# Gate products placed beside the position and content products of a fused vision-transformer kernel

## Chip, cores and metric

One core of a Trainium2 chip runs the whole program in one launch. The metric is the device time in microseconds, the median of three runs.

## The reference

Images are cut into patches and turned into 512-wide tokens (`h`), attended over the 32 images at each patch position with a relative position term, and then sent through a gated mixture of 16 experts. What matters here is the gate, a small product of every token with a 512 x 16 matrix, and the attention scores:

```python
AC = jnp.einsum('ibnd,jbnd->ijbn', q_h + r_w_bias, k_h)             # content scores
BD = _rel_shift(jnp.einsum('ibnd,jnd->ijbn', q_h + r_r_bias, r_k))  # position scores
attn_prob = jax.nn.softmax((AC + BD) * scale, axis=1)
...
logits = xf @ switch_w.T + switch_b                                 # the gate
routes = jnp.argmax(jax.nn.softmax(logits, axis=-1), axis=-1)
```

## The kernel before

The first stage handles 144 tiles of 128 tokens in 48 groups of three, in a loop over groups whose first and last passes are written out; a second stage then runs the experts. Each engine has its own program, and semaphores order them. Dense products use the whole 128 x 128 array and are made in three half-precision parts. Position scores, content scores and the gate are strip products: four matmuls, each with a 128 x 32 stationary operand, write four strips of 32 output partitions. The gate has two parts: part 0 multiplies the turned normalised tokens (`wT_hi`, `wT_lo`), part 1 the turned attention output (`attnT_hi`, `attnT_lo`); their results share the PSUM tile of the position scores, so the next group's position scores wait until VectorE has read the logits out (`take_logits`). TensorE turns the next group's tokens (`turn_u`) in the middle of the current group's output projection (`project`), and VectorE makes their low halves `wT_lo`, which the next group's first query product needs.

Of the kernel before, what the change touches and what calls it, by code (L numbers as in the profile page):

```python
# [19 lines left out]
IMAGES, CHANNELS, SIDE, PATCH = 32, 3, 384, 16  # L20
# [45 lines left out]
def hold_until(eng, waits, passed):  # L66


    for sem, value in waits:
        if not isinstance(value, int) or value > 0:  # L70
            eng.wait_ge(sem, value)  # L71
            eng.sem_inc(passed, 1)  # L72
# [253 lines left out]
def tower(nc, io, sb):  # L326

    ctx = ExitStack()
    with ctx:
# [83 lines left out]

            return (bd_ps if c < 2 else turn_ps)[:, c % 2, 0:GTOK]

        gate_ps = bd_ps[:, :, 0:TPG * IMAGES]

        @block.tensor
        def _(pe):
# [33 lines left out]
            def query_key(g, e):  # L453

                if e == 0:
                    pe.wait_ge(s["w_los"], DC * g + DC)
                if e >= 2:
                    pe.wait_ge(s["qk_ready"], 2 * DC * g + e - 1)
                for c in range(DC):
                    cols = slice(e * P, (e + 1) * P)  # L460
                    last = three(turn_ps[:, e % 2, 0:GTOK], sb["qkv_hi"][:, c, cols], sb["qkv_lo"][:, c, cols],
                                 wT_hi[:, c, :], wT_lo[:, c, :], c == 0, c == DC - 1)
                last.then_inc(s["qk_mm"], 1)

            def expert_peaks():

                pe.wait_ge(s["expert_peaked"], 1)
                pe.transpose(turn_ps[0:EXPERTS, 0, 0:P], expert_peak[:], ident[:]).then_inc(s["expert_peaks_mm"], 1)
                pe.wait_ge(s["expert_peaked"], 3)
                pe.matmul(turn_ps[:, 1, 0:EXPERTS], sb["ones"][0:EXPERTS, :], peak_diag[:], start=True, stop=True).then_inc(s["expert_peaks_mm"], 1)  # L470

            def gate(g, part):

                x_hi, x_lo = ((wT_hi, wT_lo), (attnT_hi, attnT_lo))[part]
                for c in range(DC):
                    for half in (x_hi, x_lo):
                        for q in range(QUADS):
                            rows = slice(q * IMAGES, (q + 1) * IMAGES)
                            last = pe.matmul(gate_ps[rows, part, :], sb["gate_w"][:, part, c, :, :].rearrange("p a e -> p (a e)"),
                                             half[:, c, :].rearrange("p (t k) -> p t k", t=TPG)[:, :, rows],  # L480
                                             start=c == 0 and half is x_hi, stop=c == DC - 1 and half is x_lo)
                if part == 1:
                    last.then_inc(s["gate_mm"], 1)

            def position_scores(g, bank):

                if bank == 0:
                    hold_until(pe, [(s["qk_ready"], 2 * DC * g + DC),
                                    (s["logits_read"], g)], pe_passed)
                for t in range(TPG):  # L490
                    for n in (2 * bank, 2 * bank + 1):
                        at = (t * 2 + n % 2) * 2 * IMAGES
                        for q in range(QUADS):
                            toks = slice(t * P + q * IMAGES, t * P + (q + 1) * IMAGES)
                            last = pe.matmul(bd_ps[q * IMAGES:(q + 1) * IMAGES, bank, at:at + 2 * IMAGES], qT[:, n, toks],
                                             sb["rk"][:, n, :, :].rearrange("p a r -> p (a r)"), start=True, stop=True)
                last.then_inc(s["bd_mm"], 1)

            def values(g, tiles):

                for t in tiles:
                    if t == 0:
                        wait(pe, s["h2_ready"], TPG * g)
                    elif t == 2:
                        pe.wait_ge(s["v_ready"], TPG * g + 1)
                    for c in range(DC):
                        cols = slice(t * P, (t + 1) * P)
                        last = three(wide_ps[:, t % 2, :], wT_hi[:, c, cols], wT_lo[:, c, cols],
                                     sb["qkv_hi"][:, c, 2 * D:], sb["qkv_lo"][:, c, 2 * D:], c == 0, c == DC - 1)
                    last.then_inc(s["v_mm"], 1)  # L510

            def content_scores(g, bank):

                if bank == 0:
                    pe.wait_ge(s["qk_ready"], 2 * DC * g + 2 * DC)
                for t in range(TPG):
                    for n in (2 * bank, 2 * bank + 1):
                        at = (t * 2 + n % 2) * 2 * IMAGES
                        for q in range(QUADS):
                            toks = slice(t * P + q * IMAGES, t * P + (q + 1) * IMAGES)  # L520
                            last = pe.matmul(ac_ps[q * IMAGES:(q + 1) * IMAGES, bank, at:at + 2 * IMAGES]
                                             .rearrange("p (a j) -> p a j", a=2), qT[:, n, toks], kT[:, n, :, toks],
                                             start=True, stop=True)
                last.then_inc(s["ac_mm"], 1)
# [35 lines left out]
            def step(i, first, last):  # L560

                for e in range(DC + 1):
                    query_key(i, e)
                position_scores(i, 0)
                position_scores(i, 1)
                query_key(i, DC + 1)
                query_key(i, DC + 2)
                query_key(i, DC + 3)
                values(i, (0,))
                content_scores(i, 0)  # L570
                content_scores(i, 1)
                values(i, (1, 2))
                if not last:
                    tokenize(i + 1, False, (0, 1))
                attend(i)
                if not last:
                    tokenize(i + 1, False, (2,))
                project(i, last, (0, 1))
                gate(i, 0)
                if not last:  # L580
                    turn_u(i + 1, False)
                project(i, last, (2,))
                gate(i, 1)

            tokenize(0, True, (0, 1, 2))
            turn_u(0, True)
# [1 line left out]
            with pe.Fori(1, GROUPS - 1) as i:  # L588
                step(i, False, False)
            step(GROUPS - 1, False, True)  # L590
            expert_peaks()


# [92 lines left out]
        def _(dve):  # L686
# [52 lines left out]
            def take_logits(g):  # L739

                dve.wait_ge(s["gate_mm"], g + 1)
                wait(dve, s["logits_added"], 2 * g)
                dve.transpose(halves[:], gate_ps.rearrange("p w (t b) -> p w t b", t=TPG)).then_inc(s["logits_read"], 1)
# [48 lines left out]
            def position_scores(g):  # L792

                wait(dve, s["sum_ready"], g)
                for bank in range(2):
                    dve.wait_ge(s["bd_mm"], 2 * g + bank + 1)
                    ins = dve.tensor_add(bd[:].rearrange("p r (b t h) -> p b t h r", b=2, t=TPG)[:, bank],
                                         bd_ps[:, bank, 0:GTOK].rearrange("p (t h r) -> p t h r", t=TPG, h=PAIRS),
                                         sb["bd_const"][:, 2 * bank:2 * bank + 2, :, :].rearrange("p n a r -> p (n a) r")
                                         .unsqueeze(1).broadcast_to([P, TPG, PAIRS, IMAGES]))  # L800
                ins.then_inc(s["bd_ready"], 1)
# [48 lines left out]
                        dve.bn_aggr(mv2[:, t, :], stats2[:, t, :]).then_inc(s["stats2_ready"], 1)  # L850

            def step(i, first, last):
                if not first:
                    take_logits(i - 1)
                piece_peak(i)
                if not last:
                    patches_lo(i + 1, 0)
                position_scores(i)
                if not last:
                    patches_lo(i + 1, 1)  # L860
                if not first:
                    gate_logits(i - 1)
                if not last:
                    patches_lo(i + 1, 2)
                if not first:
                    gate_choice(i - 1)
                scores_max(i)
                probabilities(i)
                turn_probs(i)
                if not first:  # L870
                    rank(i - 1)
                if not last:
                    tokens(i + 1, 0)
                    tokens(i + 1, 1)
                attention_lo(i)
                if not last:
                    tokens(i + 1, 2)
                residual(i, (0, 1))
                if not last:
                    activations_lo(i + 1)  # L880
                residual(i, (2,))
# [657 lines left out]
```

## Time and profile before

| what | value |
|---|---|
| time, median of 3 runs | 3230.47 us (3230.06 to 3232.12) |
| the profiled execution: its own time / its span | 3234.36 us / 3232.5 us |
| TensorE busy | 3117.9 us, 96% of the span |
| VectorE busy | 1994.5 us, 62% |
| ScalarE busy | 1229.7 us, 38% |
| GpSimd busy | 1048.3 us, 32% |
| mean granted TensorE clock | 0.989 |

The span is the profiled execution from first to last instruction. TensorE's busy time counts overlapping matmuls once, and the distance between the starts of matmuls tells what each costs in the stream, since one begins while the one before is still draining. The third number of a timeline row ("0.38") is the length of the row's work, not its distance to the next.

### The profile page before, as it was taken

To read this page: it belongs to the slowest core of one execution; us is meant where nothing else is said; L and a number is where in the kernel's file an instruction comes from. 1 tells how busy PE (TensorE), PEld (TensorE's weight loads), DVE (VectorE), ACT (ScalarE), POOL (GpSimd) and SP (SyncE) were. 2 spreads that over 40 slices of the span, in tenths; PEclk is the share of its full clock that TensorE was granted. 3 is DMA by queue.
4 is the path that set the end of the run, shared out by engine and by line. 5 is a ranking of instruction groups with operands and counts; after the bars stand their busy time and mean duration, and the time that the engine had idled before them with its cause. 6 is when DMAs were issued, how large, how long until landed. Compare 5 with 4: busy or idle time off the path is not lost. (4 is left out here: it accounts for less than half of the span.)

```text
span 3232.5 us, 75912 instructions
## 1 busy us (share of the span) xinstructions
PE 3117.9 (96%) x29424; PEld 1954.9 (60%) x29424; DVE 1994.5 (62%) x3469; ACT 1229.7 (38%) x1915; POOL 1048.3 (32%) x1874
## 2 busy tenths in 40 slices
PE   4999999999999999999999999999999948999998
PEld 4666666666666666666666666666666634555554
DVE  4465656556565656565656565565656576777776
ACT  2434343434444443434343434344444442222221
POOL 1122222222222222232222222222222225777776
PEclk9999999999999999999999999999999979999999
DMA  4122131313131322222231313131313136257222
GB/s 165 64 83 106 68 116 68 106 68 106 68 106 68 106 74 100 82 91 93 81 107 67 116 68 106 68 106 68 106 69 105 61 124 207 61 158 255 69 63 68
DMA packets 148762, 312.55 MB, mean 97 GB/s; under 512 B 37772, under 2 KB 38412, under 8 KB 146160
## 3 DMA queue, kind: packets, MB, share of 16 engines
q1 hardware_dynamic: 109296, 259.40, 22.8%
q0 software_dynamic: 39424, 52.57, 5.1%
q8 instruction: 28, 0.46, 0.1%
q14 instruction: 14, 0.11, 0.0%
HBM read 219.17 MB, written 178.96 MB: 123 GB/s over the span
## 5 line engine op out<-in xcount | busy, mean ns | idle before, releaser
L422 PE MATMUL turn_ps<-wT_hi,qkv_hi_sb 128*128 128x384 f16 x1536 | 502.8, 327 | 3.6 <-DVE wT_lo L736 1.2
L423 PE MATMUL turn_ps<-wT_lo,qkv_hi_sb 128*128 128x384 f16 x1536 | 502.3, 327 | 0.0
L424 PE MATMUL turn_ps<-wT_hi,qkv_lo_sb 128*128 128x384 f16 x1536 | 501.7, 327 | 0.0
L422 PE MATMUL wide_ps<-tok_hi_sb,x_hi 128*128 128x512 f32 x864 | 357.0, 413 | 10.3 <-DVE x_lo L717 10.3
L717 DVE TENSOR_TENSOR x_lo<-x_raw_sb,x_hi 128x768 fp32r<-128x768 f32 x144 | 139.8, 972 | 345.8 <-ACT x_hi L599 345.8
L424 PE MATMUL wide_ps<-tok_hi_sb,x_lo 128*128 128x512 f32 x864 | 342.4, 396 | 0.0
L423 PE MATMUL wide_ps<-tok_lo_sb,x_hi 128*128 128x512 f32 x864 | 342.3, 396 | 0.0
L620 ACT ACTIVATE kT_sb<-turn_ps,qkv_b_sb,down_sb 64x384 f32<-64x384 f32 x384 | 256.2, 667 | 110.7 <-PE turn_ps L424 106.9
L956 POOL TENSOR_TENSOR kept<-coef,xf_sb 128x3 f32<-128x3 f32 x48 | 9.3, 193 | 851.6 <-DVE xf_sb L772 851.6
L1335 PE MATMUL prod<-w_hi_sb,xT_hi 128*128 128x512 f16 x704 | 267.6, 380 | 0.0
L1336 PE MATMUL prod<-w_lo_sb,xT_hi 128*128 128x512 f16 x704 | 267.6, 380 | 0.0
L1337 PE MATMUL prod<-w_hi_sb,xT_lo 128*128 128x512 f16 x704 | 267.5, 380 | 0.0
L1263 ACT ACTIVATE xT_hi<-turn 128x512 f16<-128x512 f32 x176 | 105.0, 596 | 385.6 <-PE turn L1324 385.6
L1367 POOL DMA_INDIRECT gathered_rows_sb<-token_rows,now x176 | 220.7, 1254 | 58.5 <-issue 51.1
L616 ACT ACTIVATE qT<-turn_ps,qkv_b_sb,down_sb 128x384 f32<-128x384 f32 x192 | 128.1, 667 | 273.7 <-PE turn_ps L424 273.7
L605 ACT ACTIVATE u<-h,shift,scale 128x512 f32<-128x512 f32 x144 | 112.1, 810 | 307.1 <-POOL shift L918 307.1
L422 PE MATMUL wide_ps<-out_hi_sb,attnT_hi 128*128 128x512 f16 x576 | 218.8, 380 | 1.3 <-DVE attnT_lo L832 1.3
L422 PE MATMUL wide_ps<-qkv_hi_sb,wT_hi 128*128 128x512 f16 x576 | 218.8, 380 | 0.0
L423 PE MATMUL wide_ps<-qkv_lo_sb,wT_hi 128*128 128x512 f16 x576 | 218.3, 379 | 0.0
L424 PE MATMUL wide_ps<-qkv_hi_sb,wT_lo 128*128 128x512 f16 x576 | 218.3, 379 | 0.0
L423 PE MATMUL wide_ps<-out_lo_sb,attnT_hi 128*128 128x512 f16 x576 | 218.3, 379 | 0.0
L424 PE MATMUL wide_ps<-out_hi_sb,attnT_lo 128*128 128x512 f16 x576 | 218.3, 379 | 0.0
(220 smaller groups left out, 6091.6 us busy)
## 6 DMA issues: line engine op xcount, KB each, us to landing
x_raw_sb<-in_patches SPq DMA_DIRECT2D x144, 384.0 KB, 5.2
token_rows<-xf_sb SPq DMA_DIRECT2D x48, 774.0 KB, 5.9
token_rows<-resid_sb SPq DMA_DIRECT2D x48, 768.0 KB, 3.7
out_rows<-resid_sb SPq DMA_DIRECT2D x48, 768.0 KB, 4.0
shift_scratch<-bd SPq DMA_DIRECT2D x48, 384.0 KB, 2.3
bd<-shift_scratch SPq DMA_DIRECT2D x192, 96.0 KB, 2.1
piece<-in_expert_pieces SPq DMA_DIRECT2D x48, 341.5 KB, 3.2
w_raw_sb<-in_expert_wT SPq DMA_DIRECT2D x16, 1024.0 KB, 5.7
```

Source lines behind the costliest of these rows:

```text
L422: pe.matmul(out, a_hi, b_hi, start=first, stop=False)
L423: pe.matmul(out, a_hi, b_lo, start=False, stop=False)
L424: return pe.matmul(out, a_lo, b_hi, start=False, stop=last)
L605: act.activation(u[:, t, :], h[:, t, :], ACT.Identity, bias=shift[:, 1, t:t + 1], scale=scale[:, 1, t:t + 1]).then_inc(s["u_ready"], 1)
L616: last = act.activation(qT[:, e, :], turn_ps[:, e % 2, 0:GTOK], ACT.Identity, bias=sb["qkv_b"][:, e:e + 1], scale=qkv_down)
L620: last = act.activation(kT[rows, e - DC, par, :], turn_ps[rows, e % 2, 0:GTOK], ACT.Identity, bias=sb["qkv_b"][rows, e:e + 1], scale=qkv_d ...
L717: dve.tensor_sub(x_lo[:, t, :], x_raw[:, t, :], x_hi[:, t, :].bitcast(F32)).then_inc(s["x_los"], 1)
L1263: act.activation(xT_hi[:, k % 2, :], turn[:, k % 2, :], ACT.Copy, scale=ROW_SCALE).then_inc(xT_his, 1)
L1335: pe.matmul(prod[:, k % 2, :], hi, w_hi[:, half, c, :], start=c == 0, stop=False)
L1336: pe.matmul(prod[:, k % 2, :], hi, w_lo[:, half, c, :], start=False, stop=False)
L1337: last = pe.matmul(prod[:, k % 2, :], lo, w_hi[:, half, c, :], start=False, stop=c == DC - 1)
L1367: pool.indirect_dma_start(rows[:, slot, :], None, io["rows"], bass.IndirectOffsetOnAxis(ap=now[:, half, slot:slot + 1], axis=0), bounds_ch ...
```

## The change

Part 0 of the gate moves from between the two pieces of the output projection to just ahead of the same group's content scores. Part 1 moves from the end of the group to just behind the next group's position scores; the last group's part 1 is issued after the loop. Both parts now write free columns of the content scores' PSUM tile. The wait for `logits_read` goes from the position scores to part 0 of the gate, and VectorE takes the logits after the position scores instead of at the head of the group.

```diff
-        gate_ps = bd_ps[:, :, 0:TPG * IMAGES]
+        gate_ps = ac_ps[:, :, GTOK:GTOK + TPG * IMAGES]
...
             def gate(g, part):
+                if part == 0:
+                    hold_until(pe, [(s["logits_read"], g)], pe_passed)
...
             def position_scores(g, bank):
                 if bank == 0:
-                    hold_until(pe, [(s["qk_ready"], 2 * DC * g + DC),
-                                    (s["logits_read"], g)], pe_passed)
+                    hold_until(pe, [(s["qk_ready"], 2 * DC * g + DC)], pe_passed)
...
                 position_scores(i, 0)
                 position_scores(i, 1)
+                if not first:
+                    gate(i - 1, 1)
                 query_key(i, DC + 1)
                 query_key(i, DC + 2)
                 query_key(i, DC + 3)
                 values(i, (0,))
+                gate(i, 0)
                 content_scores(i, 0)
                 content_scores(i, 1)
...
                 project(i, last, (0, 1))
-                gate(i, 0)
                 if not last:
                     turn_u(i + 1, False)
                 project(i, last, (2,))
-                gate(i, 1)
...
             step(GROUPS - 1, False, True)
+            gate(GROUPS - 1, 1)
             expert_peaks()
...
             def step(i, first, last):          # VectorE
-                if not first:
-                    take_logits(i - 1)
                 piece_peak(i)
                 if not last:
                     patches_lo(i + 1, 0)
                 position_scores(i)
+                if not first:
+                    take_logits(i - 1)
```

## Rows read from the trace of the kernel before

**Rows 1.** Timeline of TensorE, end of one group: start us, length us, work.

```profile
1507.50 0.88 PE L450 MATMUL turn_ps<-ident_sb,u 128*128 128x128 f32 x6
...
1511.03 0.38 PE L423 MATMUL wide_ps<-out_lo_sb,attnT_hi 128*128 128x512 f16 x1
1511.24 0.38 PE L424 MATMUL wide_ps<-out_hi_sb,attnT_lo 128*128 128x512 f16 x1
1511.55 0.23 PE L479 MATMUL bd_ps<-attnT_hi,gate_w_sb 128*32 128x96 f16 x4
...
1511.86 0.22 PE L479 MATMUL bd_ps<-attnT_lo,gate_w_sb 128*32 128x96 f16 x4
...
1512.13 0.33 PE L422 MATMUL turn_ps<-wT_hi,qkv_hi_sb 128*128 128x384 f16 x1
```

**Rows 2.** Timeline of ScalarE, the same group: its last `u` tile.

```profile
1505.83 0.81 ACT L605 ACTIVATE u<-h,shift,scale 128x512 f32<-128x512 f32 x1 [4.10 <-POOL shift L918]
```

**Rows 3.** Timeline of VectorE, the same group: its last two `wT_lo` chunks.

```profile
1509.55 1.01 DVE L736 SCALAR_TENSOR_TENSOR wT_lo<-ac_ps,wT_hi 128x384 f16<-128x384 f32 x2
```

## The prediction

> TensorE bounds the first stage: it is busy almost without a break, so whatever shortens its stream there shortens the kernel, as long as no other engine becomes late.
>
> The change removes no product. It removes changes between dense and strip products. In [rows 1] dense products start 0.21 us apart, but the gate's first four start 0.31 us after the last dense one: 0.10 us are lost going in. The gate's eight steps are 0.044 us apart (0.31 / 7), so after the last one, at 1511.86, the next dense product should start at 1511.90; it starts at 1512.13, 0.23 us late. Coming out probably costs as much as going in, 0.10 us; the remaining 0.13 us I put down to the loop turning round. The other gate part stands between dense products as well, and I estimate 0.10 in and 0.10 out for it too. In their new places both parts join a strip block that pays for its own entry and exit, and the gate's own 0.35 us per part simply moves. That saves 0.40 us per group, 19 us over 48 groups. Dense products now run up to the loop's end, which may hide some of its 0.13 us: up to 6 us more; I count 2.
>
> The moved parts also covered other engines. Without part 0, the turning of the tokens would start about 0.55 us earlier than 1507.50 [rows 1], near 1506.95; the last `u` ends at 1506.64 [rows 2], so about 0.3 us of margin is left. The next group's first query product would come about 1510.9, after part 0 and part 1 have both gone; `wT_lo` ends at 1510.56 [rows 3], again 0.3 us of margin. Both should hold. The logits are read later, but their next use, part 0 ahead of the content products, is several microseconds behind.
>
> The strongest way to the other side: strip products of different types do not join freely, so the 0.40 us stays, and in most groups both margins are overrun by some 0.1 us, which gives about 3240 us.
>
> I predict 3209 us, between 3199 and 3219, with chances of 0.87 for faster, 0.09 for within 0.2% and 0.04 for slower.

## The result, and the profile after

The changed kernel takes 3199.66 us (median of five runs, 3198.55 to 3200.87) where the kernel before took 3232.12 us in the same series (3230.06 to 3232.66): a ratio of 0.9901, with a 95% interval of 0.989 to 0.9912, 32.5 us less. The predicted time was 3209 us, the range 3199 to 3219.

The page of the kernel after, its first lines:

```profile
span 3197.9 us, 75866 instructions
## 1 busy us (share of the span) xinstructions
PE 3084.7 (96%) x29424; PEld 1957.4 (61%) x29424; DVE 1991.1 (62%) x3469; ACT 1224.7 (38%) x1915; POOL 1067.2 (33%) x1874
```

TensorE has the same 29424 matmuls and still fills 96% of its span; its busy time fell by 33.2 us (3117.9 before). The other engines' work hardly changed. So the stream of matmuls itself got shorter.

Two groups in the view by stretches, each from one first query product to the next; the columns are the stretch, its length, the busy time of TensorE, of its weight loads, of VectorE, ScalarE and GpSimd, the granted clock, the DMA share and GB/s. The kernel before:

```profile
1459.29:1512.13 52.84, 52.79 (x539) 33.84 (x539) 31.59 (x59) 21.78 (x34) 13.42 (x31) 1.00 0.24 89
1512.13:1564.96 52.83, 52.78 (x538) 33.85 (x539) 31.59 (x59) 21.78 (x34) 12.85 (x31) 1.00 0.26 89
```

The kernel after:

```profile
1491.65:1543.77 52.12, 52.12 (x540) 33.94 (x538) 31.51 (x58) 21.68 (x34) 13.56 (x31) 1.00 0.26 90
1543.77:1595.89 52.12, 52.12 (x540) 33.93 (x538) 31.52 (x58) 21.67 (x34) 13.69 (x31) 1.00 0.25 90
```

A group takes 52.12 us instead of 52.83, at a granted clock of 1.00 in both. 47 groups of 0.71 us are 33.4 us, which accounts for the whole gain. The busy column hides most of it: only 0.05 us per group were idle before. The rest is matmuls that started late behind one whose end still counted as busy, so the distance between starts has to be read.

The timeline of the kernel after, all engines, the end of a group, answering to [rows 1, 2, 3]:

```profile
1538.75 0.81 ACT L608 ACTIVATE u<-h,shift,scale 128x512 f32<-128x512 f32 x1 [4.28 <-POOL shift L921]
...
1539.44 0.38 PE L423 MATMUL wide_ps<-out_lo_sb,attnT_hi 128*128 128x512 f16 x1
1539.65 0.38 PE L424 MATMUL wide_ps<-out_hi_sb,attnT_lo 128*128 128x512 f16 x1
1539.87 0.82 PE L450 MATMUL turn_ps<-ident_sb,u 128*128 128x128 f32 x6
...
1541.18 0.38 PE L422 MATMUL wide_ps<-out_hi_sb,attnT_hi 128*128 128x512 f16 x1
...
1542.39 1.01 DVE L739 SCALAR_TENSOR_TENSOR wT_lo<-ac_ps,wT_hi 128x384 f16<-128x384 f32 x2
...
1543.34 0.38 PE L423 MATMUL wide_ps<-out_lo_sb,attnT_hi 128*128 128x512 f16 x1
1543.55 0.38 PE L424 MATMUL wide_ps<-out_hi_sb,attnT_lo 128*128 128x512 f16 x1
1543.77 0.33 PE L422 MATMUL turn_ps<-wT_hi,qkv_hi_sb 128*128 128x384 f16 x1
1543.93 0.33 PE L423 MATMUL turn_ps<-wT_lo,qkv_hi_sb 128*128 128x384 f16 x1
```

Where the gate stood, dense product follows dense product at the plain distance of 0.22 us, both into the turning of the tokens (1539.65 to 1539.87) and across the turn of the loop (1543.55 to 1543.77). The two margins held: the last `u` ends at 1539.56 and is asked for at 1539.87; `wT_lo` ends at 1543.40 and is asked for at 1543.77. The same holds at all 47 such places of the trace, with 0.30 us to spare or more.

The timeline of TensorE in the kernel after, the two blocks that took the gate in:

```profile
1501.24 0.33 PE L424 MATMUL turn_ps<-wT_hi,qkv_lo_sb 128*128 128x384 f16 x1
1501.49 1.55 PE L496 MATMUL bd_ps<-rk_sb,qT 128*32 128x64 f32 x96
1502.86 0.23 PE L481 MATMUL ac_ps<-attnT_hi,gate_w_sb 128*32 128x96 f16 x4
...
1503.15 0.23 PE L481 MATMUL ac_ps<-attnT_lo,gate_w_sb 128*32 128x96 f16 x4
1503.31 0.34 PE L422 MATMUL turn_ps<-wT_hi,qkv_hi_sb 128*128 128x384 f16 x1
...
1511.55 0.38 PE L424 MATMUL wide_ps<-qkv_hi_sb,wT_lo 128*128 128x512 f16 x1
1511.86 0.23 PE L481 MATMUL ac_ps<-wT_hi,gate_w_sb 128*32 128x96 f16 x4
...
1512.16 0.22 PE L481 MATMUL ac_ps<-wT_lo,gate_w_sb 128*32 128x96 f16 x4
1512.21 1.51 PE L522 MATMUL ac_ps<-kT_sb,qT 128*32 128x64 f32 x96
1513.65 0.39 PE L422 MATMUL wide_ps<-qkv_hi_sb,wT_hi 128*128 128x512 f16 x1
```

The content block starts 0.05 us after the gate's last four, one ordinary step: strip products of half and of full precision join with no gap to be seen. The position block with part 1 lasts 1.82 us and the content block with part 0 lasts 1.80 us, where each lasted 1.48 us alone.

Median lengths over the groups of the loop, each from the start of a stretch's first matmul to the start of the next stretch:

| stretch, us | before | after |
|---|---|---|
| projection, first piece | 5.28 | 5.19 |
| gate part 0, alone | 0.45 | - |
| turning of the tokens | 1.37 | 1.31 |
| projection, second piece | 2.68 | 2.59 |
| gate part 1, alone | 0.58 | - |
| query products up to the position block | 9.94 | 9.84 |
| position block | 1.48 | 1.82, with part 1 |
| content block | 1.48 | 1.80, with part 0 |

By the unrounded medians the first three rows give 0.605 us back and the content block takes 0.317: part 0 nets 0.29 us. The next three give 0.764 and the position block takes 0.340: part 1 nets 0.42 us (0.43 from the rounded lengths). Together that is the 0.71 us per group. The experiments ask whether the two parts are two separate gains, and what the second one is made of.

### The profile page after: what moved, and what is told of

Read it like the earlier page. It is cut to its first block and busy times, and to the rows that moved or that the text cites. A ratio compares the mean times of both kernels' runs of the same rounds, so it can differ in the third digit from the quotient of the medians.

```text
span 3197.9 us, 75866 instructions
## 1 busy us (share of the span) xinstructions
PE 3084.7 (96%) x29424; PEld 1957.4 (61%) x29424; DVE 1991.1 (62%) x3469; ACT 1224.7 (38%) x1915; POOL 1067.2 (33%) x1874
## 5 line engine op out<-in xcount | busy, mean ns | idle before, releaser
L422 PE MATMUL wide_ps<-tok_hi_sb,x_hi 128*128 128x512 f32 x864 | 356.6, 413 | 10.4 <-DVE x_lo L720 10.4
L422 PEld LDWEIGHTS turn_ps<-wT_hi,qkv_hi_sb 128*128 128x128 f16 x1536 | 150.3, 98 | 107.1 <-DVE wT_lo L739 1.6
```

The lines of the kernel that those rows point to most:

```text
L422: pe.matmul(out, a_hi, b_hi, start=first, stop=False)
```

## The experiments

The four kernels ran in one series; the kernel before had a median of 3229.55 us in it (3226.59 to 3231.64).

**Part 0 alone.** From the kernel before, with the logits in columns of their own:

```diff
-        gate_ps = bd_ps[:, :, 0:TPG * IMAGES]
+        gate_ps = bd_ps[:, :, GTOK:GTOK + TPG * IMAGES]
...
                 values(i, (0,))
+                gate(i, 0)
                 content_scores(i, 0)
...
                 project(i, last, (0, 1))
-                gate(i, 0)
```

(`gate` also waits for `bd_ready` ahead of part 0, which is given long before.)

> Only part 0 of the gate moves, to just ahead of the content products; part 1 stays at the end of the loop's body. My theory: each block of strip products standing alone among dense products loses time going in and coming out. By the two traces, the stretch from the last dense product ahead of the old place of part 0 to the second piece of the projection falls from 1.92 to 1.31 us, and the content block grows by 0.31 us, so 0.29 us per group come back, 14 us over 48 groups: a ratio to before of 0.9957. Rival (the gain is all at the turn of the loop): no change, 1.000.

Measured: 3215.38 us, a ratio of 0.9957 (0.9941 to 0.9974), 14.2 us less. Part 0 brings what its seams say, and the rival that puts everything at the loop's turn falls. Part 1 still ends the loop's body here. TensorE's timeline of this kernel there:

```profile
1501.35 0.22 PE L481 MATMUL bd_ps<-attnT_lo,gate_w_sb 128*32 128x96 f16 x4
1501.61 0.33 PE L422 MATMUL turn_ps<-wT_hi,qkv_hi_sb 128*128 128x384 f16 x1
1501.78 0.33 PE L423 MATMUL turn_ps<-wT_lo,qkv_hi_sb 128*128 128x384 f16 x1
```

The late first query product is still there (0.26 us behind the last four, 0.27 before), but the second query product is no longer late (0.17 us behind the first instead of 0.24 at 1512.37 before). So the profiled run has groups 0.38 us shorter, more than the 0.29 us that part 0 accounts for. The timed 14.2 us fit 0.29 best (14 us over the groups), but the interval, about 8 to 19 us, takes in 0.38 too (18 us).

**Part 1 alone.** From the kernel before; part 0 stays in the projection, its logits in bank 0 of the position scores' tile, part 1's in bank 1 of the content scores' tile, and VectorE takes them with two transposes behind the position scores:

```diff
-        gate_ps = bd_ps[:, :, 0:TPG * IMAGES]
+        gate_ps = (bd_ps[:, 0, GTOK:GTOK + TPG * IMAGES], ac_ps[:, 1, GTOK:GTOK + TPG * IMAGES])
...
                 position_scores(i, 1)
+                if not first:
+                    gate(i - 1, 1)
...
                 project(i, last, (2,))
-                gate(i, 1)
```

(The wait for `logits_read` goes from the position to the content products.)

> Only part 1 of the gate moves, from the end of the loop's body to behind the next group's position products; part 0 stays inside the projection. My theory: the way in and out is saved, and beside it the cost of turning the loop round right behind strip products, which the trace after shows as gone: 0.77 us lost there before, 0.34 us added to the position block, so 0.43 us per group, 20 us in all: a ratio of 0.9937. Rival (switching alone, the same for either part): half of the measured gain, 16 us, 0.995. A second rival (the gain is in the wait for the logits) expects nearly all of the 32 us here.

Measured: 3211.72 us, a ratio of 0.9945 (0.9929 to 0.9962), 17.8 us less. The interval takes in 20 us and 16 us alike, so the time alone does not tell my theory from an even split; it does exclude that the part holds nearly all of the gain. With the 14.2 us of part 0 the sum is 32.0 us, against 32.5 for both: within intervals of some 5 us to either side of each, the gains are separate and add up.

**Part 1 with dense neighbours, away from the loop's turn.** From the kernel after:

```diff
                 for e in range(DC + 1):
                     query_key(i, e)
+                    if e == 1 and not first:
+                        gate(i - 1, 1)
                 position_scores(i, 0)
                 position_scores(i, 1)
-                if not first:
-                    gate(i - 1, 1)
```

> The kernel after, but part 1 stands between the second and the third query product of the next group: dense products on both sides, two query products behind the turn of the loop. My theory (switch and loop turn are two costs): only the switch comes back, 0.10 us going in and 0.11 to 0.17 us coming out, so 0.21 to 0.27 us per group, 10 to 13 us above the kernel after: 3210 to 3212 us, 0.993 to 0.994 of before. Rival (no cost of the loop turn, a lone strip block at either place costs the same): the whole 0.43 us per group come back, 20 us above the kernel after, about 3220 us, 0.997.

Measured: 3208.81 us, a ratio of 0.9933 (0.9916 to 0.995), against 0.9901 for the kernel after: 0.0032 of 3230 us, about 10 us, come back. The two intervals together leave roughly 4 to 17 us, so the rival's 20 us are outside. TensorE's timeline of this kernel around the gate:

```profile
1502.21 0.33 PE L424 MATMUL turn_ps<-wT_hi,qkv_lo_sb 128*128 128x384 f16 x1
1502.47 0.23 PE L481 MATMUL ac_ps<-attnT_hi,gate_w_sb 128*32 128x96 f16 x4
...
1502.78 0.22 PE L481 MATMUL ac_ps<-attnT_lo,gate_w_sb 128*32 128x96 f16 x4
1502.92 0.34 PE L422 MATMUL turn_ps<-wT_hi,qkv_hi_sb 128*128 128x384 f16 x1
1503.10 0.33 PE L423 MATMUL turn_ps<-wT_lo,qkv_hi_sb 128*128 128x384 f16 x1
```

The query product comes 0.14 us behind the last four gate products, and the next 0.18 us behind it. By median lengths the query products with the gate among them take 10.40 us instead of 9.84, and the position block 1.48 instead of 1.82: 0.22 us per group, 10.4 us over 47. The same block at the loop's end cost 0.42. The remaining 0.20 us belong to its place at the loop's end.

The kernel before holds the control for that. Its first and last passes are written out, so two of the 47 passages from the gate to the next group's queries do not turn the loop round. In these two the first query product comes 0.15 us behind the last gate products; in the other 45 it comes 0.25 to 0.30 us behind, mostly 0.27. TensorE's timeline of the kernel before, at a passage that turns the loop and at the one that leaves it:

```profile
2515.69 0.22 PE L479 MATMUL bd_ps<-attnT_lo,gate_w_sb 128*32 128x96 f16 x4
2515.96 0.33 PE L422 MATMUL turn_ps<-wT_hi,qkv_hi_sb 128*128 128x384 f16 x1
2516.21 0.34 PE L423 MATMUL turn_ps<-wT_lo,qkv_hi_sb 128*128 128x384 f16 x1
...
2568.52 0.22 PE L479 MATMUL bd_ps<-attnT_lo,gate_w_sb 128*32 128x96 f16 x4
2568.67 0.34 PE L422 MATMUL turn_ps<-wT_hi,qkv_hi_sb 128*128 128x384 f16 x1
2568.85 0.33 PE L423 MATMUL turn_ps<-wT_lo,qkv_hi_sb 128*128 128x384 f16 x1
```

From the last gate products to the second query product it is 0.52 us with the turn and 0.33 us without: 0.19 us, the size that the experiment left over.

The trace also has the instructions with which TensorE's sequencer turns the loop (the line of the loop's head in the kernel): their durations in ns, lowest, median and highest, then the start in us. The kernel before at the turn of [rows 1], then the kernel after at the turn shown above:

```profile
L588 PEldq COMPARE_BRANCH  x1: 208/208/208, 1511.8 to 1511.8; - x1
L588 PEldq FUSED_REGOPS  x1: 50/50/50, 1512.0 to 1512.0; - x1
```

```profile
L590 PEldq COMPARE_BRANCH  x1: 207/207/207, 1540.6 to 1540.6; - x1
L590 PEldq FUSED_REGOPS  x1: 50/50/50, 1540.9 to 1540.9; - x1
```

Before, the turn runs while the last gate products go by and is over only just ahead of the first query product at 1512.13. After, it is over about 2.8 us ahead of the first query product at 1543.77, with twelve dense products still to start.

**Wait and order alone.** From the kernel before; no product moves:

```diff
-        gate_ps = bd_ps[:, :, 0:TPG * IMAGES]
+        gate_ps = bd_ps[:, :, GTOK:GTOK + TPG * IMAGES]
...
+                if part == 0:
+                    hold_until(pe, [(s["logits_read"], g)], pe_passed)
...
-                    hold_until(pe, [(s["qk_ready"], 2 * DC * g + DC),
-                                    (s["logits_read"], g)], pe_passed)
+                    hold_until(pe, [(s["qk_ready"], 2 * DC * g + DC)], pe_passed)
...
-                if not first:
-                    take_logits(i - 1)
                 piece_peak(i)
...
                 position_scores(i)
+                if not first:
+                    take_logits(i - 1)
```

> All gate products stay in their old places; only the rest of the change is made: the logits lie in columns of their own, the position products no longer wait for the logits, part 0 does, and VectorE takes the logits behind the position scores. My theory: no time comes from these, 1.000 within 0.002. Rival (the gain comes from the removed wait or from VectorE's new order): a large part of the 32 us, 0.990 to 0.996.

Measured: 3232.62 us, a ratio of 1.0011 (1.0001 to 1.002). No gain comes from the wait or from VectorE's order; if anything they cost 3 us. The median lengths of the eight stretches in its trace are those of the kernel before to within 0.02 us, so no place was found for the 3 us, and the kernel before itself had medians 2.6 us apart in the two series.

## Why the prediction was right, and where it was short

The main cause is as forecast: on a TensorE that never rests, a block of strip products (128 x 32 stationary) standing alone between dense products (128 x 128) loses time on its way in and out, and the change puts the gate's two blocks where strip products already pay for that. With the first gate part moved alone the kernel took 3215.38 us against 3229.55, 14.2 us less; with the second moved alone 3211.72 us, 17.8 us less; both together gave 32.5 us. By the traces the way in and out is about 0.51 of the 0.71 us saved per group; the other 0.20 us is the turn of the loop, which the strip products at the loop's end left uncovered. The Trainium skill says in "TensorEngine Tiling (Array Packing)", section Key Properties, that a change of the tiling mode drains TensorE. The trace fits this as far as it goes: about 0.10 us is lost going in and 0.10 us or more coming out, and the weight load for the next product waits until that product starts. A full drain is not shown: by its recorded end the dense product ahead still runs when the strips start (1511.24 and 0.38 us long, against 1511.55).

Point by point:

- *No product is removed.* Right: 29424 matmuls in both, and the gate adds 0.34 us to the position block and 0.32 us to the content block, about the 0.35 us forecast per part.
- *Going in and coming out cost 0.10 us each, 0.40 us per group.* Right in kind, too small. In the medians of the trace the first part nets 0.29 us, and the second, put between two query products away from the loop's turn, costs 0.22 us: 0.51 us per group, some 24 us instead of 19. The prediction counted the late start of the first dense product behind the strips. It missed that this product also delays what follows: the turning of the tokens took 1.37 us behind the gate and 1.31 us behind dense products, and the second query product came 0.17 us behind the first instead of 0.16. And the content block with the gate ahead took 1.80 us, less than 1.48 and 0.35.
- *The loop's turn costs 0.13 us, of which perhaps 2 us in all come back.* The turn was named, but its size is the step that failed. Moving the second part away from the loop's end but between dense products, the kernel took 3208.81 us, 0.9933 of before against 0.9901 for the full change: only about half of that part's 0.42 us is the way in and out, and 0.20 us is its place at the end of the loop. The kernel before shows the same in its written-out passes: 0.15 us from the last gate products to the next query where the loop does not turn, 0.25 to 0.30 us where it does, and the second query product is late as well (0.25 us behind the first). With dense products up to the loop's end the distance across the turn is 0.22 us, the ordinary one: all of it is hidden. TensorE's sequencer, whose branch and register instructions at the turn stand in the trace, is done with them 2.8 us before the next query product starts, where before it was done 0.06 us ahead of it. That is 0.20 us in each of 45 turns, 9 us instead of 2.
- *Both margins of 0.3 us hold.* Right: the last `u` is ready 0.31 us before it is asked for, and the last `wT_lo` 0.37 us before.
- *Strip products of different types might not join freely.* They do: half-precision gate products follow full-precision position products, and precede full-precision content products, at 0.04 to 0.06 us from four to four, their ordinary step.
- *The moved wait and the later reading of the logits cost nothing.* With these alone the ratio was 1.0011 (1.0001 to 1.002), so they are no source of the gain.

Both misses have the same sign: 0.11 us of switching and about 0.16 us at the turn, per group, are 0.27 us, some 13 us over the groups by the trace. By the measured times the saving was 32.5 us where 21 were forecast, 11 us more; 3199.66 us lies only 0.7 us inside the low edge of the range, and part of that is luck, as the kernel before was itself 1.7 us slower in this series than the 3230.47 us that the forecast started from.

## What to carry to other kernels

When TensorE is busy throughout, look at the distances between the starts of matmuls, not at idle time: most of this gain was counted as busy. Collect small strip products beside other strip products, even across groups of work, after checking what they covered for the other engines. And let a loop's body end in long dense products: very short ones at its end leave nothing queued to hide the turn behind.

## What the runs showed of the hardware that was not expected

A change between dense and strip products shows in the weight loads. TensorE's weight loads in the kernel with the second gate part between two query products, around that part:

```profile
1502.05 0.10 PEld L424 LDWEIGHTS turn_ps<-wT_hi,qkv_lo_sb 128*128 128x128 f16 x1
1502.46 0.10 PEld L481 LDWEIGHTS ac_ps<-attnT_hi,gate_w_sb 128*32 128x32 f16 x4 [0.32 <-issue]
1502.92 0.10 PEld L422 LDWEIGHTS turn_ps<-wT_hi,qkv_hi_sb 128*128 128x128 f16 x1
1502.93 0.10 PEld L423 LDWEIGHTS turn_ps<-wT_lo,qkv_hi_sb 128*128 128x128 f16 x1
```

Between products of one shape the load for the next product starts some 0.01 us or less behind the start of the product before (1502.05, for the product at 1502.21). At the change into strips it waits until 1502.46, together with its own product at 1502.47, and at the change out until 1502.92. Each change then costs about the 0.09 to 0.10 us that one load lasts. What holds the load is not shown; a change of number type alone does not (the dense half-precision products and the full-precision turning of the tokens join at 0.22 us in the changed kernel).

The turn of TensorE's loop cost about 0.2 us behind matmuls that start 0.011 us apart (four in 0.044 us) and nothing behind matmuls 0.22 us apart. In the kernel before, the sequencer's last instruction of the turn ends 0.06 us ahead of the first query product in every one of the 45 turns; in the changed kernel it ends 2.8 us ahead. The branch itself lasts 0.208 us in the median of the turns and 0.076 us in the pass that leaves the loop. That difference of 0.13 us is near the 0.12 us by which the first query product is late, though no run separates the branch from the register work behind it. The Trainium skill gives about 108 ns for a compare-and-branch ("Advanced Engine Details and Errata", section Control Flow Timing); the trace differs, with 208 ns and 76 ns.

The second query product's extra 0.08 us comes on top, and it comes and goes: that product is 0.23 us or more behind the first in 43 of the 45 turns of the kernel before and in 38 of 45 with only the wait and VectorE's order changed, but in only 3 of 45 with the first part moved alone, though the loop turns behind the same gate block in all three. Why is open.
